# Causal masks partly moved into free rows of the score stacks, rotary partners by a shuffle, and two products moved to GpSimd, in a fused attention and linear layer

## The edit

- Both stacks get 53 constant rows (75 to 127): in the query stack row r holds -3e38 for a query of its tile below r, in the key stack row r holds a one at column r of each tile. In `query_scores` the diagonal tile is a matmul of its own over all 128 rows, the tiles before it one over 72 rows; the separate mask matmul now covers columns 1 to 74 of the diagonal tile in place of 128. `key_scores` reads 75 rows. Rows 72 to 74 of the query stack are set to zero by three rows that come with the placement from DRAM, and the constant rows are copied in at the start by ScalarE, VectorE and GpSimd in place of fills.
- The third projection (rotary partners) goes in the steady batches. ScalarE copies the projection out of PSUM, VectorE shuffles the partitions by pairs, and GpSimd makes both products and their sum, in groups 0 and 1 in place of group 2. The cosine product was VectorE's.
- The maxima are transposed from a tile of 128 columns (48 used) in place of 48.
- The product of x1 with the inverse block scales (t_q) moves from VectorE to GpSimd.

```diff
@@ -36,6 +36,7 @@
 STACK = PARTS * PARTS * DH
+FILLED = STACK + PARTS
 SLOTS = 11
+PAIR_SWAP = [row ^ H for row in range(2 * H)]
...
@@ -63,7 +66,7 @@
             (1, 1, "yT"), (1, 3, "mT"), (1, 5, "attn"), (1, 7, "projC"),
-            (2, 1, "projR"), (2, 3, "mT"),
+            (2, 3, "mT"),
             (2, 10, "oT"), (3, 3, "mT"), (3, 6, "v")]
...
@@ -380,13 +391,14 @@
-                q_src = q_rows[par].rearrange("i d c -> (i d) c")[:, h0 * T:h1 * T]
+                q_src = q_rows[par][:, h0 * T:h1 * T]
                 k_src = k_rows[par].rearrange("j i d c -> (j i d) c")[:, h0 * T:h1 * T]
                     r = j * PLAIN_ROWS
-                    sp.dma_start(q_stack[par][r:r + PLAIN_ROWS, h0:h1, :].rearrange("p h t -> p (h t)"), q_src) \
+                    count = PLAIN_ROWS + (PARTS if j == PARTS - 1 else 0)
+                    sp.dma_start(q_stack[par][r:r + count, h0:h1, :].rearrange("p h t -> p (h t)"), q_src[0:count]) \
                       .then_inc(placed, 16)
...
@@ -440,15 +452,23 @@
             sp.sem_inc(out_free, 1)
-            sp.wait_ge(consts_set, 1)
-            sp.wait_ge(ones_set, 1)
+            sp.wait_ge(no_max_set, 1)
+            for i in range(2):
+                sp.dma_start(q_rows[i, PLAIN_ROWS:, :].rearrange("r (a b c) -> (r a) b c", b=2, c=P),
+                             max_parts[i][0:96, :].unsqueeze(1).to_broadcast([96, 2, P])) \
+                  .then_inc(zero_rows_written, 16)
             write_plain(0, 0)
+            sp.wait_ge(zero_rows_written, 16 * 2)
+            settle(sp, settled)
+            sp.wait_ge(diag_rows_set[0], 8)
+            settle(sp, settled)
             sp.wait_ge(c_written, 16 * ROW_WRITES)
             write_plain(1, 1)
+            sp.wait_ge(diag_rows_set[1], 8)
             all_steps(sp, step)
...
@@ -572,11 +592,15 @@
                 for i, h in enumerate(heads):
-                    pe.matmul(bank[:, i * width:(i + 1) * width], q[0:STACK, h, qb * P:(qb + 1) * P],
-                              k[0:STACK, h, 0:width], start=(i == 0), stop=False, skip_group_check=True)
+                    c0, c1 = i * width, (i + 1) * width
+                    if qb > 0:
+                        pe.matmul(bank[:, c0:c1 - P], q[0:STACK, h, qb * P:(qb + 1) * P],
+                                  k[0:STACK, h, 0:qb * P], start=(i == 0), stop=False, skip_group_check=True)
+                    pe.matmul(bank[:, c1 - P:c1], q[:, h, qb * P:(qb + 1) * P], k[:, h, qb * P:width],
+                              start=(i == 0 and qb == 0), stop=False, skip_group_check=True)
                 nh = len(heads)
-                diag = bank[:, 0:nh * width].rearrange("p (h k) -> p h k", h=nh)[:, :, qb * P:width]
-                mm = pe.matmul(diag, ident_bf[:], neg_mask[:, 0:nh, :], start=False, stop=True,
+                diag = bank[:, 0:nh * width].rearrange("p (h k) -> p h k", h=nh)[:, :, qb * P + 1:qb * P + FILLED]
+                mm = pe.matmul(diag, ident_bf[:], neg_mask[:, 0:nh, 1:FILLED], start=False, stop=True,
                                skip_group_check=True)
...
@@ -597,8 +621,8 @@
                 for h, kb, col in pieces:
-                    mm = pe.matmul(ps_t[:, col:col + T - kb * P], k[:, h, kb * P:(kb + 1) * P],
-                                   q[:, h, kb * P:T], start=True, stop=True, skip_group_check=True)
+                    mm = pe.matmul(ps_t[:, col:col + T - kb * P], k[0:FILLED, h, kb * P:(kb + 1) * P],
+                                   q[0:FILLED, h, kb * P:T], start=True, stop=True, skip_group_check=True)
                 mm.then_inc(sk_ready, 1)
...
@@ -692,6 +716,11 @@
+            act.wait_ge(diag_rows_made, 2)
+            for h in range(0, HALF, HG):
+                nc.scalar.activation(q_stack[0][64:128, h:h + HG, :].rearrange("p h (b c) -> p (h b) c", c=P),
+                                     diag_q[64:128, :].unsqueeze(1).to_broadcast([64, HG * TB, P]), ACT.Copy) \
+                  .then_inc(diag_rows_set[0], 1)
             act.wait_ge(w_fused, 1)
...
@@ -720,10 +749,11 @@
                     for s in range(SLOTS):
-                        if (g, s) == (2, 2) and is_later(b + 2):
-                            act.wait_ge(bank_ready["projR"], b + 3)
-                            reached(act, e_sin_ready, b)
-                            nc.scalar.activation(r_sb[:], misc[:], ACT.Copy).then_inc(bank_taken["projR"], 1)
+                        if (g, s) == (0, 8) and is_later(b + 2):
+                            act.wait_ge(bank_ready["projE"], b + 3)
+                            reached(act, e_cos_ready, b)
+                            reached(act, e_swapped, b)
+                            nc.scalar.activation(e_sb[:], misc[:], ACT.Copy).then_inc(bank_taken["projE"], 1)
                         if (g, s) == (1, 8) and is_later(b + 2):
...
@@ -766,7 +796,7 @@
                                   .then_inc(c_mid_ready, 1)
-                            if (g, s) == (2, 8):
+                            if (g, s) == (2, 4):
                                 act.wait_ge(e_rot_ready, cnt)
...
@@ -826,7 +856,15 @@
-            nc.vector.memset(k_stack[0][64:128, :, :].bitcast(F32), TWO_ONES).then_inc(ones_set, 1)
+            def place_diag(dst, src, h):
+                return nc.vector.tensor_copy(
+                    dst[64:128, h:h + HG, :].rearrange("p h (b c) -> p (h b) c", c=P),
+                    src[64:128, :].unsqueeze(1).to_broadcast([64, HG * TB, P]))
+            dve.wait_ge(diag_rows_made, 2)
+            for h in range(0, H, HG):
+                place_diag(k_stack[0], diag_k, h).then_inc(diag_rows_set[0], 1)
...
@@ -937,11 +975,10 @@
                               .then_inc(bank_taken["projC"], 1)
-                        if (g, s) == (0, 8) and is_later(b + 2):
-                            dve.wait_ge(bank_ready["projE"], b + 3)
-                            reached(dve, e_rot_ready, b + 2)
-                            nc.vector.tensor_tensor(e_cos[:], misc[:], cos_sb, ALU.mult) \
-                              .then_inc(bank_taken["projE"], 1)
+                        if (g, s) == (0, 9) and is_later(b + 2):
+                            dve.wait_ge(bank_taken["projE"], b + 3)
+                            reached(dve, e_sin_ready, b)
+                            nc.vector.stream_shuffle(e_swap[:], e_sb[:], PAIR_SWAP).then_inc(e_swapped, 1)
                         if is_inner(b - 1):
...
@@ -963,10 +1000,6 @@
                                 nc.vector.reciprocal(mx_inv[:], mx_scale[:]).then_inc(mx_inv_ready, 1)
-                            if (g, s) == (2, 6):
-                                dve.wait_ge(mx_inv_ready, b)
-                                nc.vector.tensor_tensor(blocks4(t_q), blocks4(x1_flat), per_block4(mx_inv),
-                                                        ALU.mult).then_inc(t_q_ready, 1)
                             if (g, s) == (2, 8):
...
@@ -1132,29 +1165,44 @@
-            pool.memset(neg_mask[:], 0.0).then_inc(zeros_set, 1)
-            pool.wait_ge(zeros_set, 3)
+            for t in (neg_mask, diag_q, diag_k):
+                pool.memset(t[:], 0.0).then_inc(zeros_set, 1)
+            pool.wait_ge(zeros_set, 5)
+            pool.affine_select(out=diag_q[:], in_=diag_q[:], compare_op=ALU.is_ge, fill=NEG_BIG, base=0,
+                               pattern=[[1, P]], channel_multiplier=-1).then_inc(zeros_set, 1)
+            pool.affine_select(out=diag_k[:], in_=diag_k[:], compare_op=ALU.not_equal, fill=1.0, base=0,
+                               pattern=[[-1, P]], channel_multiplier=1).then_inc(zeros_set, 1)
+            pool.wait_ge(zeros_set, 7)
+            for t, above in ((diag_q, 0.0), (diag_k, 1.0)):
+                pool.affine_select(out=t[:], in_=t[:], compare_op=ALU.is_ge, fill=above, base=-FILLED,
+                                   pattern=[[0, P]], channel_multiplier=1).then_inc(diag_rows_made, 1)
+            for i in range(2):
+                ins = pool.memset(max_parts[i][:], 0.0)
+            ins.then_inc(no_max_set, 1)
-            for i in range(2):
-                for h in range(0, H, HG):
-                    ins = pool.memset(q_stack[i][:, h:h + HG, :].bitcast(F32), 0.0)
-            ins.then_inc(zeros_set, 1)
-            pool.wait_ge(zeros_set, 4)
-            for h in range(0, H, HG):
-                ins = pool.memset(k_stack[1][64:128, h:h + HG, :].bitcast(F32), TWO_ONES)
-            ins.then_inc(zeros_set, 1)
-            pool.wait_ge(zeros_set, 5)
+            def place_diag(dst, src, h):
+                return nc.gpsimd.tensor_copy(
+                    dst[:, h:h + HG, :].rearrange("p h (b c) -> p (h b) c", c=P),
+                    src[:, :].unsqueeze(1).to_broadcast([P, HG * TB, P]))
+            pool.wait_ge(diag_rows_made, 2)
+            for h in range(HALF, H, HG):
+                place_diag(q_stack[0], diag_q, h).then_inc(diag_rows_set[0], 1)
-            pool.wait_ge(zeros_set, 7)
+            pool.wait_ge(zeros_set, 9)
```

(58 more changed lines are left out.)

## The program it belongs to

```python
q = jnp.concatenate([q_c, _apply_rope(q_e, cos, sin)], axis=-1)      # k the same
scores = jnp.einsum('bhqd,bhkd->bhqk', q, k) * scale
scores = jnp.where(causal[None, None], scores, -jnp.inf)
y = jnp.einsum('bhqk,bhkd->bhqd', jax.nn.softmax(scores, axis=-1), v)
x = _layernorm(x + y.transpose(0, 2, 1, 3).reshape(b, t, c) @ Wc)
# linear layer: xq, xs = _mx_quantize(x), scales = max(|block|) / 7.5
x = _layernorm(x + (xq * xs) @ (wq * ws).T + bias)
```

## Baseline

| | |
|---|---|
| median of three runs | 411.3 us (411.11 to 415.7) |
| the profiled execution's own time | 412.58 us |
| span of its profile | 411.1 us, mean granted clock 0.936 |
| PE matmul busy | 362.3 us (88%) |
| PE weight load busy | 189.3 us (46%) |
| VectorE (DVE) busy | 315.7 us (77%) |
| ScalarE (ACT) busy | 250.5 us (61%) |
| GpSimd (POOL) busy | 209.9 us (51%) |
| chain that ended last | PE 50%, DVE 29%, DMA 6%, issue 6%, ACT 5%, POOL 2% |

### One profiled run, no edit

One profiled execution on the slowest core, in us unless ns is written; L12 is line 12 of the kernel. 1 busy time (PEld: TensorE's weight loads), 2 busy tenths in 40 slices (PEclk: granted clock), 3 DMA queues, 4 the chain that ended last, 5 costly groups with the idle time before them and its releaser, 6 DMA issues.

```text
span 411.1 us, 8103 instructions
## 1 busy us (share of the span) xinstructions
PE 362.3 (88%) x2829; PEld 189.3 (46%) x2869; DVE 315.7 (77%) x541; ACT 250.5 (61%) x497; POOL 209.9 (51%) x394
## 2 busy tenths in 40 slices
PE   8815997999999999999999999999999999987642
PEld 5412443455544554455455544554455444542422
DVE  3665774667799878978897889788978798859485
ACT  1220174766786678667867786677777676768400
POOL 9700133534385648564856467645855435445313
PEclk9865598999999999999999999999999999999956
DMA  8278347513751365336532654267405710001000
GB/s 237 57 174 192 105 93 182 117 53 87 177 126 54 79 169 125 85 78 148 118 85 83 168 118 104 54 158 149 108 28 138 171 31 27 3 4 53 2 26 26
DMA packets 31704, 40.99 MB, mean 100 GB/s; under 512 B 4128, under 2 KB 28064, under 8 KB 29504
## 3 DMA queue, kind: packets, MB, share of 16 engines
q1 hardware_dynamic: 30832, 39.69, 40.2%
q10 hardware_dynamic: 832, 0.79, 0.8%
HBM read 25.40 MB, written 14.68 MB: 97 GB/s over the span
## 4 chain that ended last, share of the span: by engine, by line
PE 50%; DVE 29%; DMA 6%; issue 6%; ACT 5%; POOL 2%; ACTq 1%; SPq 0%; POOLq 0%; DVEq 0%
DVE neg_max L897 13%; PE o_ps L625 12%; PE sq_ps L575 12%; PE sk_ps L600 9%; PE sq_ps L579 4%; PE misc L517 4%; DMA q_stack<-maxT 3%; PE misc L549 2%; ACT x L758 2%; DMA k_rows<-e_parts 2%; ACT probs L795 1%; DVE r_even L1001 1%; PE misc L540 1%; DMA q_stack<-q_rows 1%; DVE amax L959 1%
## 5 line engine op out<-in xcount | busy, mean ns | idle before, releaser
L897 DVE TENSOR_REDUCE neg_max<-sq_ps 128x2 f32<-128x1024 f32 (+2 forms) x192 | 195.2, 1038 | 57.8 <-PE sq_ps L579 56.6
L795 ACT ACTIVATE probs<-sk_ps 128x512 f32<-128x512 f32 x320 | 183.2, 595 | 66.2 <-PE sk_ps L600 62.1
L575 PE MATMUL sq_ps<-k_stack,q_stack 72*128 72x512 bf16 (+3 forms) x512 | 119.1, 313 | 10.5 <-DVE neg_max L897 6.1
L600 PE MATMUL sk_ps<-q_stack,k_stack 128*128 128x128 bf16 (+3 forms) x494 | 109.4, 299 | 9.2 <-ACT probs L795 5.5
L1210 POOL TENSOR_SCALAR_AFFINE_SELECT probs<-probs 128x512 f32<-128x512 f32 x64 | 45.3, 708 | 111.3 <-ACT probs L795 111.3
L625 PE MATMUL o_ps<-probs,v_aug 128*32 128x512 f32 (+3 forms) x1024 | 89.3, 445 | 1.3 <-POOL probs L1210 0.2
L575 PEld LDWEIGHTS sq_ps<-k_stack,q_stack 72*128 72x128 bf16 x512 | 46.9, 100 | 74.0 <-issue 29.4
L579 PE MATMUL sq_ps<-neg_mask,ident_bf 128*128 128x128 bf16 (+2 forms) x330 | 80.2, 243 | 0.0
L600 PEld LDWEIGHTS sk_ps<-q_stack,k_stack 128*128 128x128 bf16 x512 | 42.4, 97 | 49.6 <-ACT probs L795 18.8
L579 PEld LDWEIGHTS sq_ps<-neg_mask,ident_bf 128*128 128x128 bf16 x352 | 35.6, 101 | 5.6 <-issue 0.3
L625 PEld LDWEIGHTS o_ps<-probs,v_aug 128*32 128x32 f32 x1024 | 22.4, 108 | 26.3 <-issue 20.5
(11 more groups left out here) (158 smaller groups left out, 404.5 us busy)
## 6 DMA issues: line engine op xcount, KB each, us to landing
k_stack<-k_rows SPq DMA_DIRECT2D x15, 576.0 KB
q_stack<-q_rows SPq DMA_DIRECT2D x45, 192.0 KB
k_rows<-c_parts SPq DMA_DIRECT2D x24, 192.0 KB, 3.3
k_rows<-e_parts SPq DMA_DIRECT2D x21, 192.0 KB, 3.2
xT<-in_xT_dram SPq DMA_DIRECT2D x8, 256.0 KB, 2.7
x_res<-in_x_dram SPq DMA_DIRECT2D x8, 256.0 KB, 3.0
out_dram<-out_sb SPq DMA_DIRECT2D x7, 256.0 KB, 3.7
probs<-in_downT_dram SPq DMA_DIRECT2D x3, 512.0 KB, 5.9
```

Source lines behind the costliest of these rows:

```text
L575: pe.matmul(bank[:, i * width:(i + 1) * width], q[0:STACK, h, qb * P:(qb + 1) * P], k[0:STACK, h, 0:width], start=(i == 0), stop=False, sk ...
L600: mm = pe.matmul(ps_t[:, col:col + T - kb * P], k[:, h, kb * P:(kb + 1) * P], q[:, h, kb * P:T], start=True, stop=True, skip_group_check=True)
L795: nc.scalar.activation(probs[g % 2][:, s // 2, half:half + T], sk_ps[s % 2][:], ACT.Exp, scale=SCALE).then_inc(exp_ready, 1)
L897: nc.vector.tensor_reduce(dst, src, AX.X, ALU.max, negate=True).then_inc(sq_taken, 1)
```

## Forecast, written ahead of the run

No single engine bounds the 42.7 us batch: a VectorE stretch, a TensorE stretch and a closing piece do. Savings of 0.93 + 0.60 + 0.59 + 0.4 = 2.5 us, taken as 1.7 over six batches (10 us), give 401.5 us, range 394 to 410.

## Measured

New time over old: 1.0135, so slower.

The changed kernel took 419.42 us (median of 5 runs, 416.8 to 433.69) against 412.33 us for the kernel before, a ratio of 1.0135 (95% interval 1.0078 to 1.0192). Measured once more, beside new runs of the kernel before, it took 419.44 us against 413.84 us, 1.0106 (1.0055 to 1.0157). It is slower by a little over 1%; the forecast was 401.5 us, faster by 10 us than the 411.3 us that it started from, range 394 to 410.

The account below looks back on a forecast made before the run.

Parts of the forecast that it names:

- gain of 1.7 us a batch: Whole kernel: terms sum to 2.5 us a batch, some falls back on the other engine; 1.7 us taken, 10 us over six batches.
- The start, left even: Before the first scores at 34.2 us: paced by VectorE and DMA, not by the fills, so no gain or loss.
- the closing piece: End of the repeating chain in middle batches: one projection matmul pair 0.93 us, ScalarE copy r_sb 0.60 us, x1 rows.
- The third projection, 0.93 us, and its copy, 0.60 us: In front of the third x1 row in each middle batch: both removed from the chain, saving 0.93 and 0.60 us.
- the VectorE stretch: After score groups 2 and 3 of a middle batch: the chain is VectorE's for about 17 us, then TensorE's for about 21.
- t_q, 0.59 us: Product on VectorE's chain: saves 0.59 us a batch; GpSimd does it in about 1.3 us, inside two slots before its reader.
- The copy that replaces the third projection's stands in group 0: ScalarE in group 0: the replacement copy stands among exponentials that PE feeds, away from the end of the chain.
- the shuffle is about even: VectorE: the shuffle takes the place of the cosine product, at about equal cost.
- the way to the other side: Strongest case against: GpSimd work slows overlapping VectorE, added short matmuls do not hide; 416 us. Slower by over 2%: chance 0.07.
- 40 ns for each of the 384 added matmuls: TensorE, in the case against: the added short matmuls with weight loads do not hide and cost 15 us in all.
- Splitting the masks is even: Score matmuls on TensorE: 512 columns split into 384 and 128 cost the same, from 0.22 and 0.06 us spacings.
- the narrower mask saves 0.4 us a batch: TensorE stretch: 54 of 128 columns saved per head, half counted for weight loads; 0.18 us a group, 0.4 a batch.

## Afterwards

### Why the prediction was wrong

Main cause: three side effects of the change cost 10.9 us, and the rest of it saved 5.3 us. The side effects are GpSimd's eight copies into the second pair of stacks at the start, three zero rows added to the placement of the query stack (27 rows in one transfer of three), and ScalarE's cast of e_rot moved from slot 8 to slot 4 of group 2. With the copies made fills, the placement back to 24 rows and the cast back at slot 8, the rest of the change took 408.57 us, where the full change takes 419.44 and the kernel before 413.84 us. Each undone alone takes 3 to 4 us off (416.48, 415.29, 415.82 us), with intervals that touch that of the full change; the three together stand clear of it. The forecast put the start at nothing and had no term for the other two. The second step that failed is the gain of 1.7 us a batch: with the three undone it was 0.6 us.

**The start, left even because VectorE and DMA pace it and not the fills.** Wrong. VectorE was indeed on the path, and the new copies slow VectorE: they read SBUF for 17.5 us beside it, and its subtraction c_parts went from 0.69 to 2.37 us, so that e_parts was ready at 25.4 us in place of 18.9 us and the first scores began 4.0 us later. With fills in their place the same instruction took 0.69 us again and the first scores came at 32.43 us. By the Trainium skill, "SBUF — State Buffer", section "Who interferes with whom", a VectorE instruction with two SBUF inputs contends with a GpSimd instruction that reads SBUF, and not with one that only writes; the trace agrees, as e_rest, c_parts and e_parts (both inputs in SBUF) slowed to 1.6 and 2.37 us, e_cos and c_rest (one input in PSUM) stayed at 0.69 us, and fills slowed none. The full clock came 12 us later (10 us in the other trace of the same kernel), and the copies are not all of that: with fills the clock rose near 58.3 us, still 6.6 us later than before, although the scores began earlier.

**The third projection, 0.93 us, and its copy, 0.60 us, leave the closing piece.** They did, and half came through: from group 1 to group 2 the distance between the row maxima fell from 11.16 to 10.4 us where PE did not wait for the maxima. Elsewhere it was eaten by a wait that the forecast had no term for. The row maxima queue behind the placement of half a batch. The kernel before waited for them twice, 2.3 us in all, before its steady batches; in the changed kernel they came 5.5 to 7.2 us after their issue, and PE waited six times, 6.2 us in all, once with the clock falling to half behind it. With 24 rows in every placement PE waited twice, 1.9 us in all. The added rows stood in the change and got no price: 12.5% more bytes in one transfer of three, 2% more in the whole placement (147 rows for half a batch in place of 144). By the Trainium skill, "DMA: Bandwidth & Descriptors", section "Why a DMA increments its semaphore by 16 and not by 1", a transfer is spread over the largest number of engines up to 16 that divides its rows; by that, 24 and 72 rows go to 12 engines and 27 rows to 9, and as an estimate from the page the busiest engine gets 13 packets for half a batch in place of 12, 8% more. The placement of a batch took 16.4 us with 27 rows and 14.4 us with 24, 14% more (15.4 us in the kernel before), so the bytes alone do not explain it. The DMA share in the three stretches from 66 to 78 us was 0.78, 0.72 and 0.85 and does not settle the split; which engine carried what no run here shows.

**From the VectorE stretch goes t_q, 0.59 us.** Wrong in kind, as far as the changed kernel shows. VectorE was busy with t_q while PE's next tile was on its way. With t_q on GpSimd VectorE waits 0.84 us there, with t_q back 0.25 us, and the groups are 10.26 us apart either way. It saved nothing. With the cast back at slot 8 the wait is 0.32 us, so there at most 0.27 of the 0.59 us can have come through; t_q was not moved alone from the kernel before.

**The copy that replaces the third projection's stands in group 0, and the shuffle is about even.** The shuffle is (744 ns against 681 for the product). But the sum that it feeds is ready earlier, and ScalarE's cast of it had moved from slot 8 of group 2 to slot 4, among the exponentials that PE waits for. That costs 0.5 us a batch: with the cast back at slot 8 groups 2 and 3 were 9.74 us apart in place of 10.27. The forecast's term of 1.7 us a batch did not look at this line of the diff. The change without its mask part, which has this cast and the slow pow below, took 417.4 us against 414.0, 1.0091: the shuffle half is a loss by itself.

**More GpSimd work slows VectorE where they overlap.** The forecast named this as the way to the other side, but at r_even, which did not change (1041 ns). It came at the start and at pow: 0.42 and 0.74 us became 0.76 and 1.26 us in each steady batch, 0.86 us of VectorE's stretch of the chain, in every kernel with the shuffle path, with t_q on either engine and the cast in either slot. The cause shows in the times: each slow pow began while GpSimd's clearing of probs or its e_rest was running and ended 0.27 to 0.29 us after it, and without such a neighbour pow took 0.43 us in the same kernel. No run moved e_rest away to get the 0.86 us back. The 416 us that the forecast gave for this other side lie near the measured 419.4 us by luck: they were made of 40 ns for each of the 384 added matmuls, which did not come.

**Splitting the masks is even, and the narrower mask saves 0.4 us a batch.** Right in kind: 128 columns end 0.06 us behind the 384, the 74-column mask takes 0.03 us in place of 0.06, and the steady batch is 42.6 us with the mask part and 43.3 us without it, 0.7 us. At full clock the 384 added matmuls with their weight loads cost nothing that can be seen.

What is left: 408.57 us is still 7 us above the forecast. Of these, 2.5 us are the starting point, 411.3 us in the forecast and 413.84 us on this chip. The other 4.5 us lie in the batches: 42.14 us against 42.75, a gain of 0.6 us where the terms added up to 2.5 and the forecast took 1.7. pow (0.86), the half of the closing piece that did not come through (0.76) and t_q (up to 0.59) add up to 2.2 us, against 0.3 us that the masks gave beyond their term; this sum is an estimate. Open is why every kernel with the mask part needs longer from its first scores to the full clock, 23 to 26 us against 17.5 us in the kernel before and 19.7 us in the change without the mask part. From its first row maxima to its third it takes 19.3 to 20.3 us, against 16.9 and 17.9, and no run takes the mask part to pieces.

### What to carry to other kernels

A row of the chain is worth its duration only if nothing else would have filled that time: before taking it out, ask when the next input of that engine arrives. Read a diff for its small lines (a slot number, three more rows in a transfer, a copy where a fill stood) and price each on the engine that it shares, for a transfer that others queue behind and a GpSimd instruction that reads SBUF are paid for by others. Look at single instructions where a group's mean moves: 0.37 us more in the mean of pow was 0.52 us more in the batches that count. And when a change gives nothing, undo its side effects together as well as one by one: alone each was near the noise, together they were 2.6%.

### What the runs showed of the hardware

- GpSimd copies of 128 x 2048 bf16 (2.2 us each) stretched VectorE's two-input 128 x 512 subtractions from 0.69 to 2.37 us, about to the length of one copy; fills of the same area by GpSimd did not.
- VectorE's one-input pow on 128 x 512 is also held: 0.43 us alone, 0.76 us where it began 0.16 us behind GpSimd's 0.64 us clearing of probs, 1.26 us where it began 0.34 us behind the 1.33 us e_rest. In all traces here it ended 0.27 to 0.29 us after the GpSimd instruction.
- Matmuls of 128 columns with a weight load each followed at 0.06 us at full clock, and a 74-column one took 0.03 us.
- After PE waited for the row maxima near 75 us, the granted clock fell from 2.4 to 1.2 GHz for over 8 us, so this wait was paid a second time. In the kernel with 24 rows PE waited at the same place (busy 2.40 of the 4 us from 70 to 74) and the clock stayed at 2.4 GHz.
